# Attention and modulated product over 64 pairs: third score round moved beside the AV product, other PSUM banks, other wait points

**Trace summary.** How to read it: one execution, slowest core, us unless ns; L and a number is a source line. 1 busy time by engine, 2 the same in 40 slices (tenths; PEclk the granted TensorE clock), 3 DMA queues, 4 the chain that set the end, 5 groups by cost and what they waited for, 6 DMA issues and landing times.

```text
span 2225.0 us, 60738 instructions
## 1 busy us (share of the span) xinstructions
PE 2201.1 (99%) x22636; PEld 1974.8 (89%) x22636; DVE 1893.7 (85%) x6738; ACT 1283.8 (58%) x5404; POOL 1059.7 (48%) x849
## 2 busy tenths in 40 slices
PE   7999999999999999999999999999999999999998
PEld 7898898988989988989889899889898998898887
DVE  6888888888888888888888888888888888888886
ACT  6465565565664655655656646556556466465563
POOL 3454544544534545445445345454354453554543
PEclk9999999999999999999999999999999999999999
DMA  5766666666667667566666676675666766766653
GB/s 210 208 181 189 200 177 195 202 186 195 189 180 204 182 187 203 176 195 202 186 195 191 178 207 179 189 202 174 195 201 184 198 189 180 204 181 187 202 168 95
DMA packets 165815, 419.71 MB, mean 189 GB/s; under 512 B 15632, under 2 KB 32784, under 8 KB 149008
## 3 DMA queue, kind: packets, MB, share of 16 engines
q1 hardware_dynamic: 165520, 415.83, 64.3%
HBM read 249.83 MB, written 165.94 MB: 187 GB/s over the span
## 4 chain that ended last, share of the span: by engine, by line
PE 94%; DVE 2%; DMA 2%; issue 1%; SPq 0%; POOL 0%; ACT 0%; POOLq 0%; DVEq 0%
PE B L876 16%; PE A L833 11%; PE B L835 11%; PE B L833 11%; PE B L834 11%; PE A L835 10%; PE A L834 10%; PE att L900 9%; PE att L916 5%; DMA p_blocks<-pB 1%; DMA pT<-p_blocks 1%; DVE S L615 0%; DVE S L625 0%; DVE pB L643 0%; DMA S<-in_wqkv 0%
## 5 line engine op out<-in xcount | busy, mean ns | idle before, releaser
L448 ACT ACTIVATE S<-S,nmax 128x129 f32<-128x129 f32 x2048 | 795.7, 405 | 792.0 <-DVE nmax L632 792.0
L365 POOL TENSOR_TENSOR S<-S,rz 128x512 f32<-128x512 f32 x512 | 555.5, 1110 | 1098.3 <-DVE rz L636 1098.3
L625 DVE CUSTOM_DVE_ANT_0 S<-S,maskb 128x129 f32<-128x129 f32 x2048 | 453.4, 287 | 18.6
L448 ACT ACTIVATION_READ_ACCUMULATOR S<-S,nmax 128x1 f32 x2048 | 415.0, 203 | 0.0
L615 DVE TENSOR_TENSOR S<-att,causal_scale 128x1032 f32<-128x1032 f32 (+2 forms) x256 | 308.8, 1226 | 13.2 <-PE att L900 5.9
L833 PE MATMUL A<-xT_hi,w_hi 128*128 128x256 f32 x1024 | 293.3, 286 | 0.3 <-DVE w_lo L574 0.2
L643 DVE STREAM_TRANSPOSE pB<-S 128x2048 f32<-128x2048 f32 x126 | 289.9, 2301 | 2.0 <-POOL S L365 2.0
L833 PE MATMUL B<-xT_hi,w_hi 128*128 128x256 f32 x1024 | 286.2, 280 | 2.3 <-DVE v L601 2.3
L835 PE MATMUL B<-xT_hi,w_lo 128*128 128x256 f32 x1024 | 286.4, 280 | 0.0
L834 PE MATMUL A<-xT_lo,w_hi 128*128 128x256 f32 x1024 | 286.0, 279 | 0.0
L835 PE MATMUL A<-xT_hi,w_lo 128*128 128x256 f32 x1024 | 285.9, 279 | 0.0
(11 more groups left out here) (102 smaller groups left out, 5274.4 us busy)
## 6 DMA issues: line engine op xcount, KB each, us to landing
p_blocks<-pB SPq DMA_DIRECT2D x126, 1024.0 KB, 4.9
pT<-p_blocks SPq DMA_DIRECT2D x504, 256.0 KB, 5.2
xT<-in_xt SPq DMA_DIRECT2D x64, 512.0 KB, 4.9
xin<-in_x SPq DMA_DIRECT2D x64, 512.0 KB, 6.1
vrow<-v_rows SPq DMA_DIRECT2D x64, 512.0 KB, 4.0
out<-xb SPq DMA_DIRECT2D x63, 512.0 KB, 6.7
maskb<-in_mask SPq DMA_DIRECT2D x64, 128.0 KB, 6.8
S<-in_wqkv SPq DMA_DIRECT2D x4, 512.0 KB, 8.0
```

The lines of the kernel that those rows point to most:

```text
L365: nc.gpsimd.tensor_tensor(s, s, rz[:, b, heads].unsqueeze(2).to_broadcast([P, HC, P]), ALU.mult).then_inc(norm_done, 1)
L448: last = nc.scalar.activation(S[b][:, h, :], S[b][:, h, :], ACT.Exp, bias=nmax[:, b, h:h + 1], accum_out=zsum[:, b, h:h + 1])
L625: last = nc.vector.tensor_tensor_reduce(out=S[b][:, h, :], in0=S[b][:, h, :], in1=maskb[:, p.slot, b, :], scale=1.0, scalar=LOWEST, op0=AL ...
```

**Old kernel.**

- time, median of 3 runs: 2226.29 us (2226.19 to 2226.69)
- the profiled execution: time, span: 2226.85 us, 2225.0 us
- mean granted TensorE clock: 0.996
- busy share: PE, DVE, ACT, POOL: 99%, 85%, 58%, 48%
- chain of work that ended last: PE 94%, DVE 2%, DMA 2%, issue 1%
- stretch 1000 to 1034 us (one step, steady part): PE 34.00 us busy, DVE 29.35, ACT 19.77, POOL 16.41
- scores of pair 1, from 62.45 to 72.8 us: granted clock at half over most of it
- first AV product (two sequences, 64 instructions): starts at 78.84 us

**Reference program.**

```python
def _L0_cond_ref(x, img, mask, ...):
    q, k, v = split(x @ c_attn_w + c_attn_b, 3)
    k = concat([img @ uk_w.T + uk_b, k])        # 129 keys
    v = concat([img @ uv_w.T + uv_b, v])
    scores = where(causal, q @ k^T / sqrt(32), -10000.) + mask
    return (softmax(scores) @ v) @ c_proj_w + c_proj_b

def _L1_cond_ref(x, y, weight):
    w = scale * weight * y[:, None, :]
    w = w * rsqrt(sum(w * w, axis=2) + 1e-8)
    return einsum('boi,bil->bol', w, x.reshape(b, 512, 128)).reshape(b, 128, 512)

x = x + _L0_cond_ref(x, cond, ...)
x = x + _L1_cond_ref(x, cond, ...)
```

**Modification.** TensorE's order in a step becomes: first round of scores, 8 products of V, second round, 16 products of V, half of K, third round, AV of the first sequence, a wait for both copies of V, AV of the second, then the rest as before. The first step runs 16 products of pair 1's V at its end, ahead of pair 1's scores. K goes to A's first bank and att's fourth, Q to att's second and third, AV to the second banks of A and B (not for the last two pairs). The modulated product waits for the first half of K's low part (`klo_half`) instead of the whole, and VectorE makes y's second low part between the two halves. VectorE copies V before it copies the third round; GpSimd scales y before it normalizes the second sequence.

```diff
+        def k_columns(c):
+            return columns(A, c) if c < 2 else att[:, 3, 256 * (c - 2):256 * (c - 2) + 256]
+        def q_columns(c):
+            return columns(att[:, 1:3], c)
+        def av_bank(p, b):
+            if p.k >= PAIRS - 2:
+                return att[:, b, :]
+            return B[:, 1, :] if b else A[:, 1, :]
...
                 if back:
                     scale_y(p.at(-1), 0)
-                if ahead:
-                    normalize(p, 1, range(0, 1))
                 if back and ahead:
                     scale_y(p.at(-1), 1)
-                normalize(p, 1, range(1 if ahead else 0, NC))
+                normalize(p, 1, range(NC))
...
-                keep_scores(p, 2)
-                row_max(p, 1, 0, H)
                 if not ahead:
+                    keep_scores(p, 2)
+                    row_max(p, 1, 0, H)
                     return last_step(p)
+                row_max(p, 1, 0, 8)
                 keep_v(p, 0)
+                keep_v(p, 1)
+                keep_scores(p, 2)
+                row_max(p, 1, 8, H)
...
-                if ahead:
-                    keep_k_lo(p.at(1))
-                if back:
-                    keep_yx_lo(p.at(-1), 1)
+                keep_k_lo(p.at(1), range(0, 2))
+                keep_yx_lo(p.at(-1), 1)
+                keep_k_lo(p.at(1), range(2, NC))
...
             def project_q(p, back):
                 for c in range(NC):
-                    if p.k > 1 and c % 2 == 0:
-                        pe.wait_ge(x1_done, p.at(-2).count(2, c // 2 + 1))
+                    if p.k == 1 and c == 0:
+                        pe.wait_ge(dn_step, 1)
...
             def project_v(p):
                 for b in range(2):
-                    pe.wait_ge(qlo_done, p.count(2, b + 1))
+                    if p.k > 1:
+                        pe.wait_ge(x1_done, p.at(-2).count(2, b + 1))
...
             def step(p, back, ahead):
                 if not back:
+                    scores_and_v(p, (8, 8, 8))
                     image_rows()
                     demod_sums(p)
                     turn_image_rows()
                     project_k(p.at(1), 0)
+                    pe.wait_ge(unit_kept, 3)
+                    project_k(p.at(1), 1)
+                    project_q(p.at(1), back)
+                    pe.wait_ge(v_kept, p.count(2, 2))
+                    early_v.append(project_v(p.at(1)))
+                    for _ in range(16):
+                        next(early_v[0])
+                    return
...
+                scores_and_v(p, (8, 16) if p.k > 1 else (8, 0))
+                project_k(p.at(1), 0)
+                score_round(p, 2)
+                attend(p.at(-1), 0)
+                pe.wait_ge(v_kept, p.count(2, 2))
+                attend(p.at(-1), 1)
                 pe.wait_ge(s_kept, p.count(8, 8))
-                if back:
-                    for b in range(2):
-                        attend(p.at(-1), b)
...
-                if ahead:
-                    project_k(p.at(1), 1)
+                project_k(p.at(1), 1)
...
                 for b in range(2):
-                    pe.wait_ge(v_kept, p.count(2, b + 1))
-                    if back:
-                        project_out(p.at(-1), b)
-                if ahead:
-                    project_q(p.at(1), back)
-                    pe.wait_ge(klo_done, p.at(1).count(1, 1))
+                    project_out(p.at(-1), b)
+                project_q(p.at(1), back)
+                pe.wait_ge(klo_half, p.at(1).count(1, 1))
```

More of the change, by code:

```diff
@@ L167, in build @@
         floor_done = sem("floor_done")
-        klo_done, qlo_done = sem("klo_done"), sem("qlo_done")
+        klo_half, klo_done, qlo_done = sem("klo_half"), sem("klo_done"), sem("qlo_done")
         rowmax_done, max_done = sem("rowmax_done"), sem("max_done")
@@ L430, in keep_q_hi @@
                 for c in range(2 * half, 2 * half + 2):
-                    last = nc.scalar.activation(qc_hi[:, c, :], columns(B, c), ACT.Identity, bias=qbias[:, c:c + 1])
+                    last = nc.scalar.activation(qc_hi[:, c, :], q_columns(c), ACT.Identity, bias=qbias[:, c:c + 1])
                 last.then_inc(qhi_done, 1)
@@ L438, in keep_k_hi @@
                     nc.scalar.activation(k_hi[:, c, :, 0:P],
-                                         columns(A, c).rearrange("p (b t) -> p b t", b=2), ACT.Identity,
+                                         k_columns(c).rearrange("p (b t) -> p b t", b=2), ACT.Identity,
                                          bias=kbias[:, c:c + 1])
@@ L542, in keep_aT_hi @@
                 for c in range(NC):
-                    last = nc.scalar.activation(aT_hi[:, b, c, :], att[:, b, P * c:P * c + P], ACT.Identity,
+                    last = nc.scalar.activation(aT_hi[:, b, c, :], av_bank(p, b)[:, P * c:P * c + P], ACT.Identity,
                                                 bias=vimgT[:, p.batch() + b, c:c + 1])
@@ L574, in splits_low, with keep_k_lo @@
                 return nc.vector.tensor_tensor(out_ap, in_ap, hi_ap.bitcast(F32), ALU.subtract)
-            def keep_k_lo(p):
+            def keep_k_lo(p, halves=range(NC)):
                 dve.wait_ge(khi_done, p.count(1, 1))
-                for c in range(NC):
-                    nc.vector.scalar_tensor_tensor(
-                        out=k_lo[:, c, :, 0:P], in0=columns(A, c).rearrange("p (b t) -> p b t", b=2),
+                for c in halves:
+                    last = nc.vector.scalar_tensor_tensor(
+                        out=k_lo[:, c, :, 0:P], in0=k_columns(c).rearrange("p (b t) -> p b t", b=2),
                         scalar=kbias[:, c:c + 1], in1=k_hi[:, c, :, 0:P].bitcast(F32), op0=ALU.add, op1=ALU.subtract)
+                    if c == 1:
+                        last.then_inc(klo_half, 1)
+                if halves[-1] < NC - 1:
+                    return
                 nc.vector.tensor_tensor(
@@ L592, in keep_q_lo @@
                     last = nc.vector.scalar_tensor_tensor(
-                        out=qc_lo[:, c, :], in0=columns(B, c), scalar=qbias[:, c:c + 1],
+                        out=qc_lo[:, c, :], in0=q_columns(c), scalar=qbias[:, c:c + 1],
                         in1=qc_hi[:, c, :].bitcast(F32), op0=ALU.add, op1=ALU.subtract)
@@ L679, in keep_aT_lo @@
                     last = nc.vector.scalar_tensor_tensor(
-                        out=aT_lo[:, b, c, :], in0=att[:, b, P * c:P * c + P],
+                        out=aT_lo[:, b, c, :], in0=av_bank(p, b)[:, P * c:P * c + P],
                         scalar=vimgT[:, p.batch() + b, c:c + 1], in1=aT_hi[:, b, c, :].bitcast(F32),
@@ L760, in step @@
                 row_max(p, 0, 6, H)
+                if not ahead:
+                    keep_scores(p, 2)
+                    row_max(p, 1, 0, H)
+                    return last_step(p)
+                row_max(p, 1, 0, 8)
+                keep_v(p, 0)
+                keep_v(p, 1)
                 keep_scores(p, 2)
-                row_max(p, 1, 0, H)
-                if not ahead:
-                    return last_step(p)
-                keep_v(p, 0)
+                row_max(p, 1, 8, H)
                 if back:
@@ L769, in step @@
                 if back:
-                    keep_v(p, 1)
                     keep_aT_lo(p.at(-1), 1)
@@ L850, in project_k @@
                     if p.k == c == 0:
-                        three_products(columns(A, c), products[0:2], final=False)
+                        three_products(k_columns(c), products[0:2], final=False)
                         pe.wait_ge(w_lo_done, 2)
-                        three_products(columns(A, c), products[2:], first=False)
+                        three_products(k_columns(c), products[2:], first=False)
                         continue
-                    last = three_products(columns(A, c), products)
+                    last = three_products(k_columns(c), products)
                 if half:
@@ L860, in project_q @@
                 for c in range(NC):
-                    if p.k > 1 and c % 2 == 0:
-                        pe.wait_ge(x1_done, p.at(-2).count(2, c // 2 + 1))
+                    if p.k == 1 and c == 0:
+                        pe.wait_ge(dn_step, 1)
                     w = slice(P * c, P * c + P)
-                    last = three_products(columns(B, c), [((w_hi[:, n, w], w_lo[:, n, w]), x_moving(p, n))
+                    last = three_products(q_columns(c), [((w_hi[:, n, w], w_lo[:, n, w]), x_moving(p, n))
                                                           for n in range(NC)])
@@ L880, in project_v, with score_round, scores_and_v @@
                             yield
-            def scores_and_v(p, back):
-                v_steps = project_v(p)
+            def score_round(p, r):
+                units = ROUNDS[r]
+                if r:
+                    pe.wait_ge(s_kept, p.count(8, units[0]))
+                for n in units:
+                    b, c, at = n // NC, n % NC, n - units[0]
```

(53 more changed lines are left out.)

**Effect.** Run time stayed within half a per cent, down by 0.40%.

| | before | after |
|---|---|---|
| time, median of 6 runs | 2226.05 us (2225.01 to 2226.69) | 2217.24 us (2215.59 to 2218.22) |
| ratio after/before | | 0.9960, 95% interval 0.9947 to 0.9973 |
| the profiled execution: time, span | 2226.85, 2225.0 us | 2215.59, 2213.7 us |
| most frequent length of a step | 33.96 us | 33.76 us |
| 61 steps, from the projection of pair 0 to that of pair 61 | 2073.38 us | 2060.75 us |

The kernel is 8.8 us (0.4%) faster. In the profiled executions the 61 steps take 12.6 us less and the start 3.0 us more; the norm sums from which the start is counted begin 1.6 us earlier (39.02 instead of 40.63 us into the span), and the tail is the same: 11.3 us of span.

A forecast was written before the change was run, and what follows sets the result against it. The prediction took TensorE to bound the kernel, busy in 34.00 of 34.00 us a step. Its sum was 2226.3 - 8.5 (steps) + 3 (start) = 2220.8 us, range 2210 to 2228.

The forecast's parts named there:

- Size of the saving: Steady steps: moving the third score round between K and AV saves 0.09 to 0.19 us a step, about 8.5 over 61.
- the handover from scores to AV: TensorE going from the third score round to AV: an added cost no row shows, estimated at 0.10 to 0.20 us.
- VectorE's slack of 4.65 us a step: Steady steps: VectorE has 4.65 us to spare per step, so its copies were laid out as ending in time.
- the early half of K's low part: Ahead of the modulated product: making this half early releases nothing, as Q ends later.
- The copies by VectorE in time for AV's bank and for the second half of K: V's copies end over 1 us before the second AV product, the third round's about 0.6 us before K's second half.
- The start: First steps: early V gains little, TensorE waits to about 79 us, half clock may follow; +3 us, between -1 and +5.
- The gap that was to be filled: TensorE's 3.40 us gap before pair 1's scores: sixteen early products of V fill most of it.

**Why the prediction came out right, and what it had wrong.**

**The main cause.** TensorE bounds the steady part, and the third round of scores moved from between two groups of V's products to the place between K and AV. Three changes of product kind (V to the round, the round to V, K to AV) become two (K to the round, the round to AV): V's 24 products took 6.09 us in three groups and take 5.88 us in two, all else equal, and the step (the most frequent distance from one output projection to the next) went from 33.96 to 33.76 us. With the round alone put back, the step was 33.96 us and the kernel took 2227.5 us, as before the change (2226.05). Over 61 steps of the profiled executions this is 12.6 us, of which 0.20 x 61 = 12.2 are this saving and the rest are occasional longer steps.

**Size of the saving: at the top of the estimate, or just above.** It was 0.20 us a step. The forecast was 0.09 to 0.19, with the handover from scores to AV, which no row showed, guessed at 0.10 to 0.20 us. It costs 0.10: 0.21 us from the last quadruple of scores to AV, where 0.11 is plain. The round costs the same 0.82 us ahead of AV as ahead of V, and AV the same 1.88 us behind scores as behind K, so what vanishes is just what V paid: 0.09 us ahead of the round and about 0.10 us behind it, where V's second product starts 0.33 us after the first instead of 0.24. The Trainium skill, in "TensorEngine Tiling (Array Packing)", Key Properties, says that changing the tiling mode, and not just the tile, drains TensorE. The trace agrees: each change between 128-row products, 32-row scores and 32-column AV shows as a start 0.08 to 0.10 us later than plain, while V goes over into K, both 128-row products, in a plain 0.23 us.

**What failed: the view that VectorE's slack of 4.65 us a step covers its new order and the new wait points.** The prediction named one of them, the early half of K's low part, and said that it releases nothing, as Q ends later. In the step this nearly held: with the wait for the whole of K's low part put back alone, the step was 33.78 us instead of 33.76. The kernel took 2221.7 us, though, 4.4 more than the changed kernel, of which the steps' 0.02 us explain 1.2 and the rest stays open. The order of y's second low part the prediction put at nothing without a reason, and the whole gain hangs on it. With that part alone put back behind K's low part, the step was 34.00 us and the kernel took 2229.5 us; with the new waits and both engines' new orders all put back it took 2231.1 us. These orders save nothing by themselves, as the run with the third round alone put back shows (2227.5 us); they keep what the third round's move saves. Slack has to be read where a chain meets TensorE, not as an idle share of a step. These are the lines of VectorE before the change; the step's projection starts at 1001.11 us:

```profile
1007.96 1.52 DVE L574 TENSOR_TENSOR yx_lo<-yx,yx_hi 128x512 fp32r<-128x512 f32 x1
1009.51 1.66 DVE L580 SCALAR_TENSOR_TENSOR k_lo<-A,biases,k_hi 128x256 fp32r<-128x256 f32 x4
1011.09 0.33 DVE L583 TENSOR_TENSOR k_lo<-kimgT,k_hi 128x8 fp32r<-128x8 f32 x1
1011.34 0.68 DVE L574 TENSOR_TENSOR yx_lo<-yx,yx_hi 128x512 fp32r<-128x512 f32 x1
```

y's second low part ends at 1012.02, 10.91 us behind the projection's start. With 0.15 us of handover, as measured where the modulated product does wait for it, the modulated product could have started 11.06 us behind the projection's start; it started at 11.25, when Q was done. That is a slack of 0.19 us. The lines of ScalarE before the change show what the third round's move does to it: the first exponential of the next pair starts at 1026.85, 8.21 us ahead of the next projection (1035.06), and the last one's end lets the high parts begin at 1007.27, 6.16 us behind this one.

```profile
1007.27 0.66 ACT L455 ACTIVATE yx_hi<-yx 128x512 fp32r<-128x512 f32 x1
...
1026.85 0.40 ACT L448 ACTIVATE S<-S,nmax 128x129 f32<-128x129 f32 x1 [12.50 <-DVE nmax L632]
```

In the changed kernel, where projections start at 996.92 and 1030.68, the first exponential starts 8.01 us ahead of the projection and the high parts begin 6.37 us behind it. The exponentials of a pair take as long as before, and TensorE does the work between them in 0.20 us less, so everything behind ScalarE comes 0.2 us later against TensorE.

```profile
1003.29 0.64 ACT L464 ACTIVATE yx_hi<-yx 128x512 fp32r<-128x512 f32 x1
...
1022.67 0.41 ACT L457 ACTIVATE S<-S,nmax 128x129 f32<-128x129 f32 x1 [12.51 <-DVE nmax L645]
```

That uses up the 0.19 us, and the small instruction ahead of y's low part (128x8: 0.33 us before the change, 0.50 in the two kernels with y's second low part behind K's) uses 0.17 more. The lines of VectorE in the changed kernel show how its new order prevents this: y's second low part, now third, ends at 1007.10, 10.18 us behind the projection, with 0.92 us to spare by the same working.

```profile
1003.98 0.68 DVE L583 TENSOR_TENSOR yx_lo<-yx,yx_hi 128x512 fp32r<-128x512 f32 x1
1005.51 0.88 DVE L589 SCALAR_TENSOR_TENSOR k_lo<-A,biases,k_hi 128x256 fp32r<-128x256 f32 x2 [0.85 <-ACT k_hi L450]
1006.30 0.80 DVE L583 TENSOR_TENSOR yx_lo<-yx,yx_hi 128x512 fp32r<-128x512 f32 x1
1007.03 0.86 DVE L589 SCALAR_TENSOR_TENSOR k_lo<-att,biases,k_hi 128x256 fp32r<-128x256 f32 x2
1007.82 0.22 DVE L596 TENSOR_TENSOR k_lo<-kimgT,k_hi 128x8 fp32r<-128x8 f32 x1
```

**The copies by VectorE in time for AV's bank and for the second half of K: right.** No step of the steady part waits for them. In the step shown V's copies end 1.17 us ahead of the second AV product (over 1 us was forecast) and the third round's copy 0.45 us ahead of the second half of K (0.6). The changed banks are a condition of this: with AV kept in the banks that hold the third round, AV waited for its copy, the step was 35.24 us and the kernel took 2312.4 us.

**The start: right in its mechanism; that its size fits is partly luck.** The forecast was that V computed early fills a gap that costs nothing, that the second sequence's AV comes no sooner as its probabilities return by DMA, and that a half-clock stretch follows: +3 us, between -1 and +5. In the profiled execution TensorE waited 8.25 us there, its clock fell to half (1.2 GHz) within this wait, AV and K behind it took 6.55 us where they take 3.95 at full clock (2.4 GHz), and the start was 3.0 us longer. The gap that was to be filled, ahead of pair 1's scores, shrank from 3.40 to 1.68 us only, as the 16 products of V also took the place of a 2.27 us wait earlier in the first step. With the early V taken out the 8.25 us wait was gone, the start was 0.2 us shorter than before the change, and the kernel took 2216.0 us, not slower than the 2217.2 with it. In the profiled executions of four other kernels with the same start the loss was 0.2 to 2.7 us, so 3 is the most that any trace shows, and the medians with and without the early V differ by 1.2 us, which is within the noise. The Trainium skill, in "TensorE: Matmul & The Clock Gate", HAM oscillation, describes waits for DMA that put TensorE back to half clock so that the next products start cold; the trace agrees, with a granted clock of 0.50 over the 1.86 us of AV behind the wait.

**The sum.** Forecast -8.5 in the steps and +3 at the start, 2220.8 us (2210 to 2228); measured 2217.2. In the profiled executions the steps gave 12.6 us, about 4 more than forecast: 0.20 us a step instead of 0.14, mostly as the handover to AV was at the low end of its estimate. That the saving survived was luck as far as the prediction goes: it had no reason for VectorE's new order, and without that order the kernel took 2229.5 us.

**What to carry to other kernels.**

Where TensorE has no idle time, count how often it changes between kinds of product (full array, row tiles, column tiles): here each change costs 0.1 to 0.2 us, a short run of small products between two long runs pays for two, and putting it beside another small-tile run saves one. Before shortening such a step, list each chain that meets TensorE in it with its slack at that point; one with 0.19 us to spare behind an engine that is idle 15% of the time can take back the whole gain. Products that become neighbours by a reordering need PSUM banks of their own: with AV in the banks of the third round, the new order lost 1.48 us a step, where it saves 0.20.

**What the runs showed of the hardware beyond what was expected.**

- A small subtraction on VectorE (128x8 values) took typically 0.22 us in the changed kernel, 0.34 before the change and 0.50 in the two kernels with y's second low part behind K's. A 128x512 subtraction on VectorE took 1.52 us and another of the same form 0.68 us in the same step of the kernel before. GpSimd was busy during all of these, the short ones too, so its being busy doesn't tell them apart; no run separates its part in this.
- The clock did not recover at once: with 30 products run without a gap from 74.95 us on, behind 4.6 us of idle time, it stayed at 0.50 (1.2 GHz) for 5 us and was 0.92 on average over the next 4.6.
- Semaphore to product: in the two kernels where it waits, the modulated product starts 0.15 us behind the end of VectorE's instruction that releases it, and its own stretch is then 5.82 instead of 5.75 us.
